# Adding the squares of g on GpSimd in a gated linear RNN layer, and one column of sums per batch on TensorE

## The chip, the cores and the metric

The kernel runs on one core of one Trainium2 chip. The metric is the device time of one execution in microseconds (us). Before the change three runs took 737.22, 739.3 and 739.83 us, median 739.3. A separate execution was recorded by the profiler; all rows below come from it.

## The reference, cut to what matters

The program is one decoder layer on x of shape 4 x 512 x 512 (batches, tokens, channels): a gated linear recurrence (called attention here), a block with 4 experts picked by the token's number, and a block with 8 experts of which each token takes two. Each of them works on the layer-normalised x and is added to x. The change lies in the first one only:

```python
i = jnp.einsum('bld,ed->ble', x, Wi)
f = jnp.einsum('bld,ed->ble', x, Wf)
gate = jax.nn.sigmoid(f)
i_in = jax.nn.silu(i) * (1.0 - gate)
_, o = jax.lax.associative_scan(combine, (gate, i_in), axis=1)   # o = gate * o_before + i_in
g = jnp.einsum('bld,ed->ble', x, Wg)
rms = jax.lax.rsqrt(jnp.mean(jnp.square(g), axis=-1, keepdims=True) + EPS)
out = g * rms * g_norm_weight * (o * jax.nn.sigmoid(o))
return jnp.einsum('ble,de->bld', out, Wo)
```

So for each token the squares of the 512 channels of g are summed, and the root of their mean scales the token's output row.

## The kernel before

The kernel writes each engine's program by hand; engines wait for each other by semaphores, and each runs its own list in order. No scheduler moves anything.

Attention is done batch by batch (b = 0 to 3, 512 tokens each), and inside a batch in four units (e = 0 to 3), one for each 128 channels. Channels lie on the partitions and the 512 tokens along the row. A unit is numbered u = 4b + e. Matrices are held as a high and a low part, so that each product takes three multiplications per 128 input channels (`three`, L561 to L563), twelve for a projection.

In a unit TensorE makes three projections into three PSUM banks, f, i and g (`units`). The others work behind it:

- ScalarE takes sigmoid of f (gate, L847) and of -f (L849), sigmoid of i (L855), splits a tile of the second block's weights (L856), then takes sigmoid of the scan's state (L863), copies the mixed product as the high part of `mixed_T` (L866), and squares g from PSUM (L868) into the one tile `gsq`.
- VectorE multiplies i by its sigmoid (L1039), by 1 - gate (L1044), runs the scan over the tokens (L1051), makes the low part of the ScalarE split (L1054), multiplies state, norm weight and sigmoid (L1057), multiplies by g (L1063, the mixed product), and subtracts the high part to get the low part of `mixed_T` (L1065). Behind unit 0 it takes the statistics of the next batch's x (L1009), behind unit 2 it normalises it (L1022). In batch 0 it also splits a weight matrix behind unit 0 and builds one-hot tables behind unit 1.
- TensorE sums the squares over channels: it uses blocks of `gsq` as weights and a column of ones, four multiplications into a PSUM bank (`square_sums`, L576). In the program these stand between the i and the g projection of the next unit, and for the last unit of a batch between the output projections. So the sums of four units are added up in PSUM.

In batches 0 and 1 ScalarE's list also holds passes that measure expert weights (L832), each followed by the start of the next load.

Between batches (`between`) TensorE turns the next batch's normalised x (L615), and multiplies the mixed product with Wo for four blocks of tokens (`out_chunks`). The first three quarters of the first block come before the sums of the last unit, the last quarter behind, since that needs the last unit's `mixed_T`. VectorE makes low parts of the turned x (L1027), the mean square from the sums (L1084), and, after GpSimd's power (L410), adds the scaled rows to x (L1092). GpSimd has almost nothing to do in this stage: two powers of 128x4 per batch (L406, L410).

The place where a batch ends and the next begins is called a seam below.

## Time and profile before

| | |
|---|---|
| median of 3 runs | 739.3 us (737.22 to 739.83) |
| span of the profiled execution, first to last instruction | 738.1 us (the page gives no other time for it) |
| PE busy | 620.2 us, 84% |
| DVE busy | 441.1 us, 60% |
| ACT busy | 277.8 us, 38% |
| POOL busy | 252.9 us, 34% |

PE is TensorE, PEld its weight load, DVE is VectorE, ACT is ScalarE, POOL is GpSimd. A row of a timeline gives the start within the span, the length, the engine, the line of the kernel, and what was written from what. A bracket gives the idle time in front of it and what ended it. The granted clock of TensorE is given as a share of 2.4 GHz: 1.00 is 2.4 GHz, 0.50 is 1.2 GHz. The attention stage takes the first 230 us or so, the 4-expert block runs to about 420 us, and the rest is the 8-expert block.

### The profile page before, as it was taken

Reading aid. Unit: us, or ns where it says so; the run is one execution under the profiler, and the core shown is the slowest. Engines: PE = TensorE matmul, PEld = TensorE weight load, DVE = VectorE, ACT = ScalarE, POOL = GpSimd, SP = SyncE. Lnnn points to the kernel's source line nnn. Section 1 sums busy time; section 2 is a strip of 40 time slices with the busy share of each in tenths; the row PEclk is TensorE's granted clock in tenths of the full one; section 3 lists DMA queues with packets and bytes.
Section 4 is the critical chain, followed back from the end, with each engine's and each line's share of the span. In section 5 each row is a group of like instructions: output and inputs, shape, how many; then the busy total and the mean of one; then the engine's idle time right before and its main releaser. Section 6 shows DMA issues by size and latency. Waiting matters only on the chain.

```text
span 738.1 us, 11515 instructions
## 1 busy us (share of the span) xinstructions
PE 620.2 (84%) x3103; PEld 433.3 (59%) x3104; DVE 441.1 (60%) x761; ACT 277.8 (38%) x403; POOL 252.9 (34%) x338
## 2 busy tenths in 40 slices
PE   2998999999993899888889702499999999999981
PEld 2777877888882677676778601255545545545540
DVE  6885466574554466777777299555555555555550
ACT  4554774542430235455444540322222222222220
POOL 1000000000002156557556462334444444444431
PEclk9999999999997899999999855699999999999997
DMA  8495982303113224555544480234444445554432
GB/s 300 147 339 178 388 287 94 133 0 118 52 58 99 72 87 152 181 179 170 212 159 143 143 334 22 57 56 77 82 82 80 84 82 85 85 85 85 84 59 28
DMA packets 42841, 95.27 MB, mean 129 GB/s; under 512 B 4416, under 2 KB 4416, under 8 KB 42560
## 3 DMA queue, kind: packets, MB, share of 16 engines
q0 software_dynamic: 13296, 35.40, 22.1%
q1 hardware_dynamic: 23184, 46.98, 18.4%
q10 hardware_dynamic: 6336, 12.58, 4.7%
q8 instruction: 13, 0.21, 0.1%
q14 instruction: 12, 0.10, 0.0%
HBM read 69.78 MB, written 25.17 MB: 129 GB/s over the span
## 4 chain that ended last, share of the span: by engine, by line
PE 51%; DVE 11%; issue 10%; POOL 9%; ACT 7%; DMA 4%; ACTq 1%; POOLq 0%; DVEq 0%
PE bank L561 15%; PE bank L562 14%; PE bank L563 14%; PE bank L701 5%; ACT attn_raw L832 3%; POOL x_rows L435 2%; POOL out_rows L456 2%; DMA out_rows<-y_rows,rows_to_scatter 2%; POOL rstd L446 2%; DMA out_rows<-x_rows,rows_to_scatter 1%; POOL x_rows_dram L463 1%; PE bank L576 1%; DMA x_rows<-x_rows_dram,rows_to_gather 1%; PE bank L723 1%; DVE scan_state L1057 1%
## 5 line engine op out<-in xcount | busy, mean ns | idle before, releaser
L528 POOL DMA_INDIRECT out_rows<-y_rows,rows_to_scatter x39 | 62.4, 1600 | 112.8 <-DVE y_rows L1460 84.0
L561 PE MATMUL bank<-x_norm_T,attn_w 128*128 128x512 f32 x192 | 77.7, 405 | 2.2 <-issue 2.2
L563 PE MATMUL bank<-x_norm_T,attn_w 128*128 128x512 f32 x192 | 76.0, 396 | 0.0
L562 PE MATMUL bank<-x_norm_T,attn_w 128*128 128x512 f32 x192 | 75.9, 395 | 0.0
L980 ACT ACTIVATE hidden<-hidden_pre 128x512 f32<-128x512 f32 x39 | 24.5, 629 | 112.6 <-DVE hidden_pre L1449 112.6
L561 PE MATMUL bank<-expert_w,hidden_T 128*128 x156 | 59.4, 381 | 5.5 <-issue 2.8
L561 PE MATMUL bank<-expert_w,x_T 128*128 x156 | 59.9, 384 | 2.3 <-DVE x_T L1437 2.3
L562 PE MATMUL bank<-expert_w,x_T 128*128 x156 | 59.9, 384 | 0.0
L563 PE MATMUL bank<-expert_w,x_T 128*128 x156 | 59.7, 383 | 0.0
L562 PE MATMUL bank<-expert_w,hidden_T 128*128 x156 | 59.1, 379 | 0.0
L563 PE MATMUL bank<-expert_w,hidden_T 128*128 x156 | 59.1, 379 | 0.0
L1437 DVE SCALAR_TENSOR_TENSOR x_T<-bank,x_T 128x512 f16<-128x512 f32 x39 | 27.0, 692 | 48.0 <-ACT x_T L973 48.0
L518 POOL DMA_INDIRECT x_rows<-x_rows_dram,rows_to_gather x39 | 41.4, 1061 | 30.9 <-POOL rows_to_gather L428 30.9
L1449 DVE SCALAR_TENSOR_TENSOR hidden_pre<-bank,undo,fc_bias_rows 128x512 f32<-128x512 f32 x39 | 29.3, 751 | 37.9 <-PE bank L563 37.9
L986 ACT ACTIVATE hidden_T<-bank,scales_i 128x512 f16<-128x512 f32 x39 | 26.8, 687 | 64.9 <-PE bank L701 64.9
L1457 DVE SCALAR_TENSOR_TENSOR y_rows<-bank,undo,fc_bias_rows 128x512 f32<-128x512 f32 x39 | 29.3, 751 | 33.6 <-PE bank L563 28.2
L701 PE MATMUL bank<-ident,x_norm 128*128 128x128 f32 x152 | 24.3, 284 | 23.5 <-ACT x_norm L909 14.4
L561 PEld LDWEIGHTS bank<-x_norm_T,attn_w 128*128 128x128 f32 x192 | 36.8, 192 | 9.6 <-issue 2.3
L563 PEld LDWEIGHTS bank<-x_norm_T,attn_w 128*128 128x128 f32 x192 | 36.8, 192 | 8.2
L562 PEld LDWEIGHTS bank<-x_norm_T,attn_w 128*128 128x128 f32 x192 | 37.0, 192 | 7.4
L406 POOL TENSOR_TENSOR rstd<-var_eps,minus_half 128x4 f32<-128x4 f32 x4 | 4.1, 1019 | 108.2 <-DVE var_eps L1017 108.2
L561 PE MATMUL bank<-ctx_w,x_norm_T 128*128 x76 | 34.4, 453 | 6.2 <-issue 4.7
(225 smaller groups left out, 1473.2 us busy)
## 6 DMA issues: line engine op xcount, KB each, us to landing
attn_raw<-in_expert_w ACTq DMA_DIRECT2D x12, 1024.0 KB, 8.9
ctx_stage<-in_expert_w SPq DMA_DIRECT2D x8, 1024.0 KB, 5.3
raw_even<-in_expert_w SPq DMA_DIRECT2D x6, 1024.0 KB, 5.4
ctx_stage<-in_ctxT SPq DMA_DIRECT2D x4, 1024.0 KB, 5.3
attn_raw<-in_expert_w SPq DMA_DIRECT2D x4, 1024.0 KB, 8.9
x_residual<-in_x SPq DMA_DIRECT2D x4, 1024.0 KB, 7.7
x_rows_dram<-x_residual SPq DMA_DIRECT2D x16, 256.0 KB, 2.2
fc_bias_rows<-in_fc_b SPq DMA_DIRECT2D x2, 2048.0 KB, 12.0
```

Of the source, the lines that this page charges most:

```text
L518: pool.indirect_dma_start(out=xg[:, k, :], out_offset=None, in_=x3_rows, in_offset=bass.IndirectOffsetOnAxis(ap=idx_in[:, k:k + 1], axis=0 ...
L528: pool.indirect_dma_start(out=out, out_offset=bass.IndirectOffsetOnAxis(ap=idx_out[:, k:k + 1], axis=0), in_=yb[:, k % 2, :], in_offset=No ...
L561: pe.matmul(dst, lhs_lo, rhs[0], start=(n == 0), stop=False)
L562: pe.matmul(dst, lhs_hi, rhs[0], start=False, stop=False)
L563: return pe.matmul(dst, lhs_hi, rhs[1], start=False, stop=last)
L701: last = pe.transpose(dst[:, c * P:(c + 1) * P], src[:, c * P:(c + 1) * P], ident[:, :])
L832: act.activation(raw[:, m % 4, :, :], raw[:, m % 4, :, :], ACT.Square, accum_out=sqs[:, m:m + 1]).then_inc(measured, 1)
L980: act.activation(hg[:, :], hb[:, :], ACT.Gelu).then_inc(hg_done, 1)
L986: act.activation(hgT[:, 0, :], ps_ht[:, :], ACT.Copy, scale=h_scale).then_inc(hgT_hi, 1)
L1437: dve.scalar_tensor_tensor(xgT[:, 1, :], ps_xt[:, :], X_SCALE, xgT[:, 0, :], ALU.mult, ALU.subtract).then_inc(xgT_lo, 1)
L1449: dve.scalar_tensor_tensor(hb[:, :], ps_h[:, :], undo[:, 0:1], one(bias1[:, ds(exp_in, 1), :]), ALU.mult, ALU.add).then_inc(hb_done, 1)
L1457: dve.scalar_tensor_tensor(yb[:, k1, :], ps_o[:, :], undo[:, 1:2], one(bias2[:, ds(exp_out, 1), :]), ALU.mult, ALU.add).then_inc(yb_done, 1)
```

## The change

Each unit's squares used to be summed over channels on TensorE. Now ScalarE writes the squares of unit 0 of a batch straight into a new tile `gacc` (its name in the rows is `g_squares_summed`), those of the other three into `gsq`; GpSimd adds `gsq` to `gacc` three times per batch (`add_squares`), and TensorE makes the four multiplications once per batch, on `gacc`. ScalarE squares before it copies the mixed product. At a seam VectorE makes two low parts of x before the mean square instead of one.

ScalarE's program in batch 2, from the scan of its first unit to the copy of its second, before:

```order
L863 ACTIVATE sigmoid_o<-scan_state 128x512 [waits go_done,state_done]
L866 ACTIVATE mixed_T<-mixed 128x512 [waits y_done,mixed_done]
L868 ACTIVATE g_squared<-bank 128x512 [waits ss_done]
L847 ACTIVATE gate<-bank 128x512 [waits state_done,f_done]
L849 ACTIVATE one_minus_gate<-bank 128x512 [waits inp_done]
L855 ACTIVATE sigmoid_i<-bank 128x512 [waits isig_done,i_done]
L856 ACTIVATE ctx_w<-ctx_stage 128x512
L863 ACTIVATE sigmoid_o<-scan_state 128x512 [waits go_done,state_done]
L866 ACTIVATE mixed_T<-mixed 128x512 [waits y_done,mixed_done]
L868 ACTIVATE g_squared<-bank 128x512 [waits ss_done]
```

and after (line numbers of the changed kernel; L870 is the sigmoid of the scan's state, L879 the copy of the mixed product):

```order
L870 ACTIVATE sigmoid_o<-scan_state 128x512 [waits go_done,state_done]
L874 ACTIVATE g_squares_summed<-bank 128x512 [waits ss_done,mixed_done]
L879 ACTIVATE mixed_T<-mixed 128x512 [waits y_done]
L854 ACTIVATE gate<-bank 128x512 [waits state_done,f_done]
L856 ACTIVATE one_minus_gate<-bank 128x512 [waits inp_done]
L862 ACTIVATE sigmoid_i<-bank 128x512 [waits isig_done,i_done]
L863 ACTIVATE ctx_w<-ctx_stage 128x512
L870 ACTIVATE sigmoid_o<-scan_state 128x512 [waits go_done,state_done]
L877 ACTIVATE g_squared<-bank 128x512 [waits gsq_added,mixed_done]
L879 ACTIVATE mixed_T<-mixed 128x512 [waits y_done]
```

The square has moved in front of the copy in each unit. It now waits for the mixed product where the copy did, and the first square of a batch has another tile.

GpSimd's program from its constants to the first operation behind attention, before (the loop runs twice):

```order
L401 AFFINE_SELECT before<-before 128x128
L406 TENSOR_TENSOR rstd<-var_eps,minus_half 128x4 [waits var1] x2
L414 UNCONDITIONAL_BRANCH
L410 TENSOR_TENSOR rms<-mean_square,minus_half 128x4 [waits ms_done]
L405 REGISTER_ALU
L406 TENSOR_TENSOR rstd<-var_eps,minus_half 128x4 [waits var1]
L414 REGISTER_ALU
L414 COMPARE_AND_BRANCH
L410 TENSOR_TENSOR rms<-mean_square,minus_half 128x4 [waits ms_done] x2
L467 TENSOR_TENSOR bounds<-bounds,minus_half 128x3 [waits bounds_done]
```

and after, batch 0, which stands in front of the loop (one pass of the loop and batch 3 are alike):

```order
L402 AFFINE_SELECT before<-before 128x128
L407 TENSOR_TENSOR rstd<-var_eps,minus_half 128x4 [waits var1]
L418 TENSOR_TENSOR g_squares_summed<-g_squares_summed,g_squared 128x512 [waits gsq_done]
L407 TENSOR_TENSOR rstd<-var_eps,minus_half 128x4 [waits var1]
L418 TENSOR_TENSOR g_squares_summed<-g_squares_summed,g_squared 128x512 [waits gsq_added,gsq_done] x2
L411 TENSOR_TENSOR rms<-mean_square,minus_half 128x4 [waits ms_done]
L425 UNCONDITIONAL_BRANCH
```

Three adds of 128x512 stand in front of each batch's power L411, and the power for the next batch's normalisation (L407) stands between the first and the second of them.

The diff:

```diff
--- before.py
+++ after.py
@@ -112,6 +112,7 @@
     wscale = at(d, "scale_of_matrix", [P, 2 * E3], f32)
     undo = at(d, "undo", [P, 2], f32)
     b1t = at(d, "fc1_bias_tile", [P, E3 * D // P], f32)
+    gacc = at(d, "g_squares_summed", [P, SEQ], f32)
 
 
 
@@ -216,7 +217,7 @@
         t_done = sem("t_done"); xT_hi = sem("xT_hi"); xT_lo = sem("xT_lo")
         f_done = sem("f_done"); i_done = sem("i_done"); g_done = sem("g_done"); ss_done = sem("ss_done")
         gate_done = sem("gate_done"); keep_done = sem("keep_done"); sigi_done = sem("sigi_done")
-        gsq_done = sem("gsq_done"); sigo_done = sem("sigo_done")
+        gsq_done = sem("gsq_done"); gsq_added = sem("gsq_added"); sigo_done = sem("sigo_done")
         isig_done = sem("isig_done"); inp_done = sem("inp_done"); state_done = sem("state_done")
         go_done = sem("go_done"); mixed_done = sem("mixed_done"); oT_hi = sem("oT_hi"); oT_lo = sem("oT_lo")
         ms_done = sem("ms_done"); rms_done = sem("rms_done"); y_done = sem("y_done"); x1_done = sem("x1_done")
@@ -409,13 +410,21 @@
                 pool.wait_ge(ms_done, b + 1)
                 pool.tensor_tensor(rms[:, :], ms[:, :], minus_half[:, :], ALU.pow).then_inc(rms_done, 1)
 
+            def add_squares(b, last):
+
+                for e in range(1, C):
+                    pool.wait_ge(gsq_done, C * b + e + 1)
+                    wait(pool, gsq_added, (C - 1) * b + e - 1)
+                    pool.tensor_tensor(gacc[:, :], gacc[:, :], gsq[:, :], ALU.add).then_inc(gsq_added, 1)
+                    if e == 1 and not last:
+                        root1(b + 1)
+                root_ms(b)
+
             root1(0)
-            root1(1)
+            add_squares(0, False)
             with pool.Fori(1, BATCH - 1) as b:
-                root_ms(b - 1)
-                root1(b + 1)
-            root_ms(BATCH - 2)
-            root_ms(BATCH - 1)
+                add_squares(b, False)
+            add_squares(BATCH - 1, True)
 
 
             def waited():
@@ -570,11 +579,11 @@
                                  (xT[:, 0, c, :], xT[:, 1, c, :]), c, c == C - 1)
                 return last
 
-            def square_sums(u, e):
-                pe.wait_ge(gsq_done, u + 1)
+            def square_sums(b):
+                pe.wait_ge(gsq_added, (C - 1) * (b + 1))
                 for t in range(TB):
-                    last = pe.matmul(ps_ss[:, t:t + 1], gsq[:, t * P:(t + 1) * P], ones[:, :],
-                                     start=(e == 0 and t == 0), stop=(e == C - 1), skip_group_check=True)
+                    last = pe.matmul(ps_ss[:, t:t + 1], gacc[:, t * P:(t + 1) * P], ones[:, :],
+                                     start=(t == 0), stop=True, skip_group_check=True)
                 last.then_inc(ss_done, 1)
 
             def units(b):
@@ -591,8 +600,6 @@
                         pe.wait_ge(raw_lo, 2)
                     wait(pe, isig_done, u)
                     project(ps_i, 1, e).then_inc(i_done, 1)
-                    if e > 0:
-                        square_sums(u - 1, e - 1)
                     if first(b) and e == 0:
                         pe.wait_ge(raw_lo, 3)
                     wait(pe, gsq_done, u)
@@ -644,7 +651,7 @@
                 turn_x(b, 1)
 
                 out_chunks(b - 1, 0, range(C - 1))
-                square_sums(C * b - 1, C - 1)
+                square_sums(b - 1)
                 out_chunks(b - 1, 0, (C - 1,))
                 turn_x(b, 2)
                 pe.wait_ge(row2_done, 1)
@@ -672,7 +679,7 @@
                 units(b)
             out_chunks(BATCH - 1, 0, range(C - 1))
             out_chunks(BATCH - 1, 1, range(C - 1))
-            square_sums(C * BATCH - 1, C - 1)
+            square_sums(BATCH - 1)
             out_chunks(BATCH - 1, 0, (C - 1,))
             out_chunks(BATCH - 1, 1, (C - 1,))
             for t in (2, 3):
@@ -862,10 +869,14 @@
                     wait(act, go_done, u)
                     act.activation(sig_o[:, :], state[:, :], ACT.Sigmoid).then_inc(sigo_done, 1)
                     act.wait_ge(mixed_done, u + 1)
+                    if e == 0:
+                        wait(act, ss_done, b)
+                        act.activation(gacc[:, :], ps_g[:, :], ACT.Square).then_inc(gsq_done, 1)
+                    else:
+                        wait(act, gsq_added, (C - 1) * b + e - 1)
+                        act.activation(gsq[:, :], ps_g[:, :], ACT.Square).then_inc(gsq_done, 1)
                     wait(act, y_done, TB * b)
                     act.activation(oT[:, 0, e, :], mixed[:, :], ACT.Copy).then_inc(oT_hi, 1)
-                    wait(act, ss_done, u)
-                    act.activation(gsq[:, :], ps_g[:, :], ACT.Square).then_inc(gsq_done, 1)
                     if isinstance(b, int) and u in MEASURES and MEASURES[u][1] is not None:
                         measure(MEASURES[u][1])
 
@@ -1080,7 +1091,7 @@
                             norm(b + 1)
 
             def mean_square(b):
-                dve.wait_ge(ss_done, C * (b + 1))
+                dve.wait_ge(ss_done, b + 1)
                 dve.tensor_scalar(ms[:, :], ps_ss[:, 0:TB], 1.0 / D, EPS, ALU.mult, ALU.add).then_inc(ms_done, 1)
 
             def residual(b, t):
@@ -1094,8 +1105,8 @@
 
             def between(b):
                 low_x(b, 0)
+                low_x(b, 1)
                 mean_square(b - 1)
-                low_x(b, 1)
                 residual(b - 1, 0)
                 low_x(b, 2)
                 residual(b - 1, 1)
```

## Rows read from the trace of the kernel before

**Rows 1.** Engines by stretch, batches 1, 3: length, busy PE PEld DVE ACT POOL, clock, DMA.
```profile
75.00:114.00 39.00, 37.86 (x180) 31.09 (x179) 23.44 (x38) 27.90 (x41) 1.01 (x1) 1.00 0.84 309
...
177.00:217.00 40.00, 40.00 (x190) 33.43 (x189) 22.05 (x29) 14.35 (x26) 0.00 (x0) 1.00 0.12 41
```

**Rows 2.** Timeline of PE, batch 2: start us, us, engine, line, operation, tiles, count.
```profile
161.63 0.39 PE L563 MATMUL bank<-x_norm_T,attn_w 128*128 128x512 f32 x1
...
161.86 0.94 PE L576 MATMUL bank<-ones_column,g_squared 128*128 128x1 f32 x8
...
162.67 0.49 PE L561 MATMUL bank<-x_norm_T,attn_w 128*128 128x512 f32 x1
```

**Rows 3.** Timeline of ACT, unit 10: sigmoid, copy, square; brackets: idle before, releaser.
```profile
152.95 0.60 ACT L855 ACTIVATE sigmoid_i<-bank 128x512 f32<-128x512 f32 x1 [0.78 <-PE bank L563]
...
158.46 0.63 ACT L866 ACTIVATE mixed_T<-mixed 128x512 fp32r<-128x512 f32 x1 [1.55 <-DVE mixed L1063]
...
159.00 0.58 ACT L868 ACTIVATE g_squared<-bank 128x512 f32<-128x512 f32 x1
```

**Rows 4.** Timeline of DVE, units 10 and 11.
```profile
159.13 0.69 DVE L1065 TENSOR_TENSOR mixed_T<-mixed,mixed_T 128x512 fp32r<-128x512 f32 x1 [0.70 <-ACT mixed_T L866]
...
159.74 1.91 DVE L1022 TENSOR_SCALAR x_norm<-x_norm,mean_var,rstd 128x512 f32<-128x512 f32 x4
...
162.69 0.69 DVE L1039 TENSOR_TENSOR scan_input<-bank,sigmoid_i 128x512 f32<-128x512 f32 x1 [1.04 <-ACT sigmoid_i L855]
...
166.85 0.69 DVE L1063 TENSOR_TENSOR mixed<-bank,scan_state 128x512 f32<-128x512 f32 x1
```

**Rows 5.** Timeline of PE, the end of batch 2.
```profile
168.24 0.39 PE L563 MATMUL bank<-attn_w,mixed_T 128*128 128x512 f32 x1
...
168.75 0.38 PE L576 MATMUL bank<-ones_column,g_squared 128*128 128x1 f32 x2
```

**Rows 6.** POOL by form (count, busy us, mean ns, idle) and timeline: large two-input operations.
```profile
L282 POOL TENSOR_TENSOR onehot_blocks<-block_of_choice_is,value_of_choice 128x936 f16<-128x936 f16 x2 | 5.3, 2669 | 12.9 <-DVE block_of_choice_is L1398 9.9 <-PE bank L759 3.0
...
434.10 8.15 POOL L500 TENSOR_TENSOR expert_w<-raw,expert_w 128x2048 f16<-128x2048 f32 x2 [4.98 <-ACT raw L943]
```

**Rows 7.** Timeline of DVE, routing of the last stage: one instruction, twice.
```profile
432.12 0.32 DVE L1365 SCALAR_TENSOR_TENSOR scratch<-scratch,expert_number 128x152 f32<-128x152 f32 x1
...
434.21 4.13 DVE L1365 SCALAR_TENSOR_TENSOR scratch<-scratch,expert_number 128x152 f32<-128x152 f32 x1
```

**Rows 8.** Timeline of POOL and of DVE in batch 0, a 128x4 power.
```profile
47.88 1.01 POOL L406 TENSOR_TENSOR rstd<-var_eps,minus_half 128x4 f32<-128x4 f32 x1 [38.85 <-DVE var_eps L1017]
...
48.60 0.69 DVE L1044 TENSOR_TENSOR scan_input<-scan_input,one_minus_gate 128x512 f32<-128x512 f32 x1
```

**Rows 9.** Timeline of DVE, batch 0: first multiply of units 1, 2 and 3.
```profile
37.67 0.67 DVE L1039 TENSOR_TENSOR scan_input<-bank,sigmoid_i 128x512 f32<-128x512 f32 x1
...
47.87 0.69 DVE L1039 TENSOR_TENSOR scan_input<-bank,sigmoid_i 128x512 f32<-128x512 f32 x1
...
56.03 0.69 DVE L1039 TENSOR_TENSOR scan_input<-bank,sigmoid_i 128x512 f32<-128x512 f32 x1
```

**Rows 10.** Timeline of ACT and PE at the end of batch 0.
```profile
64.43 1.08 ACT L877 ACTIVATE x_norm_T<-bank 128x512 fp32r<-128x512 f32 x2 [0.51 <-ACT attn_raw L832]
...
65.81 1.12 PE L615 MATMUL bank<-ident,x_norm 128*128 128x128 f32 x4 [1.86 <-DVE x_norm_T L1027]
```

**Rows 11.** Timeline of DVE, batch 1: first multiply of unit 7.
```profile
111.60 0.69 DVE L1039 TENSOR_TENSOR scan_input<-bank,sigmoid_i 128x512 f32<-128x512 f32 x1
```

**Rows 12.** Engines by stretch: the same work after the sums, batches 1 and 2.
```profile
119.70:124.12 4.42, 4.42 (x15) 3.45 (x14) 1.35 (x2) 0.60 (x1) 0.29 (x1) 0.61 0.00 0
...
170.79:173.65 2.86, 2.86 (x15) 2.30 (x14) 1.35 (x2) 0.60 (x1) 0.29 (x1) 1.00 0.25 93
```

**Rows 13.** Timelines of DVE and PE, the last unit of batch 3.
```profile
212.21 0.69 DVE L1039 TENSOR_TENSOR scan_input<-bank,sigmoid_i 128x512 f32<-128x512 f32 x1 [2.87 <-ACT sigmoid_i L855]
...
219.14 0.95 PE L576 MATMUL bank<-ones_column,g_squared 128*128 128x1 f32 x8
```

## The prediction

> **What bounds the kernel now.** I read three things in this order: the busy times of the engines by stretch, the timelines of TensorE, ScalarE and VectorE inside one unit and at the seams between batches, and the places where GpSimd and VectorE run side by side. Only the attention stage (the first 230 us or so) is touched by the change; what follows it starts when the attention is done and should just shift.
>
> Inside the units of batch 3 TensorE is busy for 40.00 of 40 us; in batch 1 for 37.86 of 39 us, while ScalarE has twice the work of batch 3 [rows 1]. So TensorE sets the pace of a unit in batches 2 and 3, and nearly does in batch 1. At the seams it is otherwise. The last projection of a batch is done long before its gated product is, and TensorE waits for ScalarE's square: its last useful multiplication starts at 168.24 and the sums at 168.75 [rows 5]. A seam is therefore timed by a chain through VectorE and ScalarE: the last unit's sigmoid, VectorE's first multiply (L1039), the scan, the mixed product, the square. From L1039 at 162.69 to the end of the mixed product, 166.85 + 0.69 = 167.54, is 4.85 us [rows 4]. I call that end M, and count what follows from it.
>
> **What is removed.** One set of sums starts at 161.86 and the next projection at 162.67, 0.81 us, and that first multiplication takes 0.49 where the others take 0.39: 0.9 us a set [rows 2]. Twelve of the sixteen sets stand between projections and go: 12 x 0.9 = 10.8 us of TensorE, 2.7 us in each batch. Whether it is time of the program depends on whether TensorE or the VectorE chain is late, so each batch is worked out by itself.
>
> **What is added, per unit.** (a) Order on ScalarE. The copy starts 158.46, the square 0.54 later [rows 3], and VectorE's low part (L1065) at 159.13, after the copy [rows 4]. With M at 158.43, just before the copy that waited for it, the low part starts at M + 0.70 and frees VectorE 0.61 later, at M + 1.31. With the square first the copy is 0.54 later, so is the low part, and VectorE is free at M + 1.85.
>
> (b) GpSimd's add, 128x512 with two inputs. No such add is in the trace. The nearest rows are the 128x2048 subtraction, 8.15 us for two, which is 1.99 ns per element and 1.02 us for 512; and the 128x936 product, 2.669 us, 2.85 ns per element and 1.46 us for 512 [rows 6]. I take 1.03, by the first, whose input is f32 as here. Square from M + 0.03 to M + 0.61, 0.05 us to pass on, add from M + 0.66 to M + 1.69.
>
> (c) The two engines together. While GpSimd ran its subtractions from 434.10, VectorE's L1365, which reads two SBUF tensors and had taken 0.32 us two microseconds before, took 4.13: it ended 0.2 us after GpSimd's instruction [rows 6, 7]. The other way, a 128x4 power on GpSimd from 47.88 to 48.89 did not hold up L1044, also of two SBUF inputs, which started at 48.60 and took its usual 0.69 [rows 8]. The new add is like the first case (full width, long), and the low part reads two SBUF tensors, the product and its high part. It would start at M + 1.24 and be held until M + 1.69, so VectorE is free at about M + 2.30 instead of M + 1.31: 1.0 us later in units 1, 2 and 3 of each batch, and 0.54 in unit 0, which has no add. That is the value I take; the other end is 0.54 everywhere. The Trainium skill (SBUF — State Buffer, Who interferes with whom) says it as a rule: "A DVE instruction with two SBUF inputs contends with a GpSimd instruction that reads SBUF", and the one that comes second waits for the whole of the first. By that rule every add costs the full 1.0 and the sum below stands; the trace agrees in rows 7 and shows an exception in rows 8; by the exception the sum is that of the second rival.
>
> (d) At a seam TensorE's sums follow the add, not the square: from M + 1.21 (168.75 - 167.54) to M + 1.74, 0.53 us later. The old cover, nine multiplications of the output projection, ends 2.7 us sooner because the sets are gone. GpSimd's queue holds nothing else here than the two small powers. VectorE does the second low part of x ahead of the mean square now, so TensorE's third turn of x waits for nothing new, and the mean square, moved behind it, is awaited by nobody on TensorE.
>
> **The sum, batch by batch.** Batch 0: VectorE works without a pause from the low part of a unit into the next L1039; the rows at 37.67, 47.87 and 56.03 show no wait [rows 9]. So every delay adds up: 0.54 (unit 0), 1.0 (unit 1), 1.0 (unit 2) = 2.54 at unit 3. The seam ends on TensorE's turn at 65.81, which waited for VectorE, which waited for ScalarE's copy at 64.43 [rows 10]; these hang on M of unit 3. Batch 0 is 2.5 us longer, and TensorE's 2.7 us buy nothing.
>
> Batch 1: the loop from one M to the next goes through ScalarE's passes that measure weights (its 27.90 us in rows 1) and stays. The last unit's L1039 at 111.60 shows no wait: the pass that normalises x stands right before it [rows 11]. One low part 1.0 later, and the sums 0.53: +1.5.
>
> Batch 2: unit 9's L1039 slips by the 0.54 of unit 8. For unit 10 the sigmoid waited 0.78 us for TensorE [rows 3]; TensorE is now 0.9 earlier, ScalarE is ready 0.54 later, so the sigmoid comes 0.24 to 0.36 earlier, say 0.3. L1039 of unit 11 waited 1.04 us [rows 4], so VectorE was free at 161.65; now 161.65 - 0.3 + 1.0 = 162.35, 0.34 earlier than before, though TensorE could have given 1.8. Sums: -0.34 + 0.53 = +0.2. TensorE's idle time there grows from 0.28 us (168.24 to 168.75 less the usual 0.23) to 0.28 + 2.7 + 0.2 = 3.2. After a shorter gap at the end of batch 1 the granted clock was 0.61 over the fifteen instructions that took 4.42 us; after this seam it was 1.00, and they took 2.86 [rows 12]. I add the difference, 1.56, once. At the end of batch 1 the slow clock is there already, so nothing is added; for batch 0 I add nothing either.
>
> Batch 3: no normalising, and L1039 waited 2.87 us [rows 13], so VectorE has room. Two sets lie before it: 212.21 - 1.8 + 4.85 = 215.26 = M, sums at M + 1.74 = 217.0 instead of 219.14: -2.1.
>
> Sum: 2.5 + 1.5 + 0.2 + 1.56 - 2.1 = +3.7 us. The page gives a span of 738.1 us; the median of the three runs is 739.3, so some 1.2 us lie around it. 738.1 + 3.7 = 741.8, and on the median 743.0.
>
> **Rivals.** (1) TensorE stays the bound: faster. If the add were short enough to end before the copy does (0.54 us, half of what rows 6 say) and no slow clock followed the seam, batches 2 and 3 would each give 2.7 - 0.5 = 2.2 and batches 0 and 1 nothing: 739.3 - 4.4 = 734.9. It decides from an add of about 0.5 us. For it: TensorE has no idle time in batch 3 [rows 1]. Against: the durations, and the unpaused VectorE of batch 0. Chance 0.10.
> (2) GpSimd doesn't hold VectorE at this shape, as in rows 8. Then 0.54 stands for 1.0: batch 0 gives 1.6, batch 1 gives 1.1, batch 2 -0.3 + 1.56, batch 3 -2.1: +1.9, 741.2. Chance 0.15.
> (3) The add takes 1.46, the upper end. 0.43 more at each step: two in batch 0 (0.86), two in batch 1 (0.86), two in batch 2 (0.86), one in batch 3 (0.43): +3.0 on 3.7, 746. One more slow stretch at a longer gap adds 1.56: 747.6. Chance 0.22.
> Something else that leaves the time as it is: 0.03. My own forecast: 0.50, between 741 and 745.
>
> **How the numbers follow.** This kernel's measurement can tell about 0.5%, 3.7 us, from no change, so the forecast lies on the line between same and slower; half of its chance goes to each side. Slower: 0.25 + 0.22 = 0.47. Same: 0.25 + 0.15 + 0.03 = 0.43. Faster: 0.10. The range is 738 to 748: it leaves out the first rival and little of the third's end.
>
> **What would show it.** GpSimd gets twelve adds; if they take 1.0 us, (b) holds. The low part L1065's counterpart shows 0.69 us in unit 0 and about 1.1 in units 1 to 3 if GpSimd holds it; 0.69 everywhere is the second rival. TensorE's idle time before the sums grows to 3 us or more at three seams, and the granted clock drops after the third too. Batch 3 alone gets shorter. The forecast is wrong if VectorE in batch 0 has pauses, if the sums no longer stand after an idle TensorE, or if the stages after the attention change by more than 1 us, in which I see no reason for it.

## The result, and the profile after

The changed kernel takes 745.64 us (median of 6 runs, 744.52 to 749.3); the kernel before took 739.26 beside it (6 runs). The ratio is 1.0098 with a 95% interval of [1.0067, 1.0129]: slower by about 7 us. The forecast was 743.0, with slower (0.47) just ahead of no change (0.43), and gave the third rival 746; its +3.7 us is about half of the measured difference. Ratios leave out executions in a slower state, of which experiments 2, 5 and 7 below have one each; their medians include it (without it they are 740.75, 740.78 and 736.30). The profiled execution has a span of 746.5 us against 738.1.

I read the profile after in the order of the prediction's steps. First the add and the low part, from the timelines of ScalarE, GpSimd and VectorE in unit 1 of the changed kernel (L877 is the square, L879 the copy, L418 the add, L1074 the mixed product, L1076 the low part):

```profile
42.26 0.69 DVE L1074 TENSOR_TENSOR mixed<-bank,scan_state 128x512 f32<-128x512 f32 x1
42.98 0.60 ACT L877 ACTIVATE g_squared<-bank 128x512 f32<-128x512 f32 x1 [1.54 <-DVE mixed L1074]
43.48 0.62 ACT L879 ACTIVATE mixed_T<-mixed 128x512 fp32r<-128x512 f32 x1
43.66 1.28 POOL L418 TENSOR_TENSOR g_squares_summed<-g_squares_summed,g_squared 128x512 f32<-128x512 f32 x1 [33.92 <-ACT g_squared L877]
44.13 1.36 DVE L1076 TENSOR_TENSOR mixed_T<-mixed,mixed_T 128x512 fp32r<-128x512 f32 x1 [1.18 <-ACT mixed_T L879]
45.42 0.46 DVE L1202 TENSOR_TENSOR onehot_blocks<-iota_row,slot 128x304 f16<-128x304 f32 x1
45.91 2.29 DVE L1204 TENSOR_TENSOR onehot_rows<-iota_row,slot 128x2048 f16<-128x2048 f32 x1
```

The mixed product ends at M = 42.95. The low part starts at M + 1.18 and takes 1.36 us where rows 4 have 0.69; it ends 0.5 us after the add, which ends at 44.94. VectorE is free for L1202 at M + 2.47; the prediction had M + 2.30. Unit 0 of each batch has no add, and there the low part takes 0.69, the smallest of its sixteen values. The rows are the twelve adds by form (busy us, mean ns, idle) and the sixteen low parts (ns: smallest, median, largest):

```profile
L418 POOL TENSOR_TENSOR g_squares_summed<-g_squares_summed,g_squared 128x512 f32<-128x512 f32 x12 | 15.4, 1285 | 181.0 <-ACT g_squared L877 181.0
...
L1076 DVE TENSOR_TENSOR mixed_T<-mixed,mixed_T x16: 692/1368/1473, 32.8 to 224.9; 128x512 fp32r<-128x512 f32 x16
```

An add takes 1.29 us; I had taken 1.03 from the first of rows 6, with 1.46 as the upper end.

To see where the time went I cut the attention in two kinds of pieces: the **units** of a batch, from the start of its first projection to the end of its last mixed product, and the **seam**, from there to the next batch's first projection. The units of the four batches before (stretch, length, busy time of PE, PEld, DVE, ACT, POOL, granted clock, DMA):

```profile
16.68:60.88 44.20, 41.83 (x197) 34.05 (x198) 38.01 (x66) 23.18 (x34) 1.01 (x1) 0.92 0.69 241
76.28:116.45 40.17, 39.03 (x186) 31.88 (x184) 25.74 (x41) 27.60 (x40) 1.01 (x1) 1.00 0.79 291
130.03:167.54 37.51, 37.51 (x182) 31.47 (x181) 25.73 (x41) 17.47 (x32) 1.01 (x1) 1.00 0.17 60
179.56:217.06 37.50, 37.50 (x178) 31.39 (x177) 21.36 (x28) 14.35 (x26) 0.00 (x0) 1.00 0.11 37
```

and after:

```profile
17.11:63.15 46.04, 40.75 (x177) 31.55 (x177) 39.23 (x66) 23.62 (x34) 3.60 (x3) 0.96 0.63 227
78.84:120.28 41.44, 37.12 (x162) 28.97 (x160) 27.28 (x41) 27.60 (x40) 3.62 (x3) 1.00 0.78 282
136.40:173.63 37.23, 35.86 (x162) 29.28 (x160) 27.09 (x41) 17.33 (x32) 3.61 (x3) 1.00 0.18 61
188.14:223.74 35.60, 35.60 (x159) 29.49 (x158) 22.71 (x28) 14.37 (x26) 2.58 (x2) 1.00 0.13 39
```

The units change by +1.84, +1.27, -0.28 and -1.90 us. In batch 0 the stretch up to the first mixed product took 15.10 us in the profiled execution before and 14.3 to 14.7 in all eleven others, so from here on I count batch 0 from the mixed product of its unit 0 to that of its unit 3: 29.10 us before (31.78 to 60.88) and 31.55 after (31.60 to 63.15), +2.45. In batch 2 TensorE now has 1.4 us of idle time that it did not have; in batch 3 it is still busy throughout and keeps its gain. The last mixed product of the attention ends at 223.74 instead of 217.06, 6.7 us later. The larger part of that was lost at the seams: +0.29, +2.54 and +2.49, from the end of one row's stretch to the start of the next. There TensorE shows this after the change (L585 are the sums):

```profile
118.51 0.39 PE L572 MATMUL bank<-attn_w,mixed_T 128*128 128x512 f32 x1
122.39 1.82 PE L585 MATMUL bank<-ones_column,g_squares_summed 128*128 128x1 f32 x8 [3.49 <-POOL g_squares_summed L418]
...
171.86 0.40 PE L572 MATMUL bank<-attn_w,mixed_T 128*128 128x512 f32 x1
175.74 1.05 PE L585 MATMUL bank<-ones_column,g_squares_summed 128*128 128x1 f32 x8 [3.48 <-POOL g_squares_summed L418]
```

The sums come at M + 2.11 at both (M is 120.28 and 173.63), and TensorE waits 3.5 us for the add. The stretch that follows, at seam 1 and at seam 2, shows the clock (columns as above):

```profile
122.39:129.30 6.91, 6.91 (x22) 5.88 (x23) 3.29 (x6) 0.61 (x2) 1.02 (x1) 0.51 0.16 60
...
175.74:180.50 4.76, 4.76 (x20) 4.04 (x21) 3.20 (x6) 0.61 (x2) 1.02 (x1) 0.64 0.21 81
```

Before, the same places read:

```profile
117.65:123.19 5.54, 5.54 (x23) 4.61 (x24) 2.95 (x6) 1.52 (x3) 1.01 (x1) 0.69 0.35 137
...
168.75:173.65 4.90, 4.90 (x27) 4.16 (x28) 2.92 (x6) 1.52 (x3) 1.01 (x1) 1.00 0.53 205
```

At seam 1 nearly all of 6.9 us ran at the level of 1.2 GHz, where before the fall covered about half of that; at seam 2, where it was 1.00, it is 0.64.

### The profile page after: what moved, and what is told of

It reads as the page before. It is cut to its first block, busy times and chain, and to the rows that moved or that the text cites. A ratio compares the mean times of both kernels' runs of the same rounds, so it can differ in the third digit from the quotient of the medians.

```text
span 746.5 us, 11357 instructions
## 1 busy us (share of the span) xinstructions
PE 616.4 (83%) x3007; PEld 424.8 (57%) x3008; DVE 449.1 (60%) x761; ACT 277.8 (37%) x403; POOL 271.4 (36%) x350
## 4 chain that ended last, share of the span: by engine, by line
PE 46%; DVE 15%; POOL 11%; issue 10%; ACT 6%; DMA 3%; POOLq 1%; ACTq 0%; DVEq 0%
PE bank L570 14%; PE bank L571 13%; PE bank L572 13%; PE bank L708 5%; POOL x_rows L444 2%; ACT attn_raw L839 2%; POOL out_rows L465 2%; POOL minus_mean_rstd L457 2%; DVE scan_state L1062 2%; DMA x_rows<-x_rows_dram,rows_to_gather 2%; POOL rstd L455 1%; POOL x_rows_dram L472 1%; DVE scan_state L1068 1%; DMA out_rows<-x_rows,rows_to_scatter 1%; DVE reductions L1364 1%
## 5 line engine op out<-in xcount | busy, mean ns | idle before, releaser
L418 POOL TENSOR_TENSOR g_squares_summed<-g_squares_summed,g_squared 128x512 f32<-128x512 f32 x12 | 15.4, 1285 | 181.0 <-ACT g_squared L877 181.0
L570 PE MATMUL bank<-expert_w,x_T 128*128 x156 | 60.8, 390 | 2.3 <-DVE x_T L1448 2.3
L571 PE MATMUL bank<-expert_w,x_T 128*128 x156 | 60.9, 390 | 0.0
L572 PE MATMUL bank<-expert_w,x_T 128*128 x156 | 60.6, 389 | 0.0
L708 PE MATMUL bank<-ident,x_norm 128*128 128x128 f32 x152 | 23.9, 280 | 22.9 <-ACT x_norm L920 13.7
```

What stands on the lines that cost most here:

```text
L418: pool.tensor_tensor(gacc[:, :], gacc[:, :], gsq[:, :], ALU.add).then_inc(gsq_added, 1)
L570: pe.matmul(dst, lhs_lo, rhs[0], start=(n == 0), stop=False)
L571: pe.matmul(dst, lhs_hi, rhs[0], start=False, stop=False)
L572: return pe.matmul(dst, lhs_hi, rhs[1], start=False, stop=last)
L708: last = pe.transpose(dst[:, c * P:(c + 1) * P], src[:, c * P:(c + 1) * P], ident[:, :])
```

## The experiments

The table has the pieces of each kernel's profiled execution (us), the end of the last mixed product against that of the kernel before, and the ratio of the timed runs to it.

| kernel | batch 0, units of batch 1, 2, 3 | seam 0, 1, 2 | end | ratio |
|---|---|---|---|---|
| before | 29.1, 40.2, 37.5, 37.5 | 15.4, 13.6, 12.0 | | |
| changed | 31.6, 41.4, 37.2, 35.6 | 15.7, 16.1, 14.5 | +6.7 | 1.0098 [1.0067, 1.0129] |
| 1 copy first | 30.8, 41.2, 36.5, 35.6 | 15.8, 16.3, 15.0 | +5.9 | 1.0105 [1.0058, 1.0152] |
| 2 square first alone | 30.2, 40.7, 37.5, 37.5 | 16.7, 11.9, 11.9 | +1.4 | 1.0029 [0.9999, 1.0059] |
| 3 early square | 28.8, 39.4, 35.6, 35.6 | 16.0, 13.0, 11.4 | -5.3 | 0.9879 [0.9841, 0.9917] |
| 4 before, early square | 28.7, 39.4, 37.5, 37.5 | 16.3, 13.0, 11.6 | -0.6 | 0.9979 [0.9952, 1.0005] |
| 5 filled seam | 31.5, 41.4, 37.2, 35.6 | 15.7, 13.0, 12.9 | +2.4 | 1.0040 [1.0015, 1.0064] |
| 6 write only | 30.2, 40.7, 36.5, 35.6 | 16.1, 14.5, 14.5 | +2.9 | 1.0091 [1.0059, 1.0122] |
| 7 short add | 30.2, 40.7, 36.4, 35.6 | 16.0, 13.7, 12.1 | -0.1 | 1.0004 [0.9971, 1.0038] |
| 8 shadow add | 30.7, 41.2, 37.5, 37.5 | 16.6, 12.0, 12.0 | +2.6 | 1.0059 [1.0033, 1.0084] |
| 9 early square, filled | 28.8, 39.4, 35.6, 35.6 | 16.1, 10.3, 10.7 | -7.9 | 0.9845 [0.9819, 0.9872] |
| 10 changed, filled | 31.6, 41.4, 37.2, 35.6 | 16.0, 12.4, 12.4 | +1.3 | 1.0002 [0.9975, 1.0030] |

The pieces of units repeat well: batch 3 takes 35.6 in every kernel with one set of sums, and batch 0 takes the same to 0.03 us in the changed kernel and experiments 5 and 10, whose units are alike. The seams repeat less, since the clock falls in some executions and not in others (seam 1 is 11.9 and 12.0 in experiments 2 and 8, whose seams are those of the kernel before or nearly so, and 13.6 in that kernel itself, 1.6 more). So I argue from the pieces first and check by the ratios.

**1, copy first.** The order on ScalarE as before, the adds as changed.

```
 act.wait_ge(mixed_done, u + 1)
+wait(act, y_done, TB * b)
+act.activation(oT[:, 0, e, :], mixed[:, :], ACT.Copy).then_inc(oT_hi, 1)
 if e == 0:
...
-wait(act, y_done, TB * b)
-act.activation(oT[:, 0, e, :], mixed[:, :], ACT.Copy).then_inc(oT_hi, 1)
```

> The changed kernel with the old order on ScalarE: the copy of the mixed product first, the square second. The adds on GpSimd and the sums once per batch stay. Then the low part starts before the add does, and takes its usual 0.69 us in every unit; VectorE is free 0.6 us behind the copy as before the change. The seam keeps its wait: square, add (1.29 us), sums, so TensorE still idles some 3 us at three seams. Theory 1 (VectorE delayed by the order and held by the add costs about 1.2 us a unit in batch 0, slow clock behind longer gaps the rest): batch 0 gets back 2 to 2.5 us, batch 1 about 1; the slow stretches stay. About 742, 3 to 4 below the changed kernel, still 2 to 3 above the one before. Theory 2 (the order is harmless, all of the loss is the add in front of the sums at the seams): no change from the changed kernel, 745 to 746. Theory 3 (order and hold are all of it): back to before or below it, 737 to 739.

Measured: no change from the changed kernel within the intervals; batch 0 gave 0.7 us back, not 2 to 2.5. The number is the one that my second theory named, but the timelines of VectorE and GpSimd show another reason than "the order is harmless":

```profile
43.21 0.69 DVE L1076 TENSOR_TENSOR mixed_T<-mixed,mixed_T 128x512 fp32r<-128x512 f32 x1 [0.70 <-ACT mixed_T L873]
43.74 1.31 POOL L418 TENSOR_TENSOR g_squares_summed<-g_squares_summed,g_squared 128x512 f32<-128x512 f32 x1 [34.17 <-ACT g_squared L879]
43.82 1.57 DVE L1202 TENSOR_TENSOR onehot_blocks<-iota_row,slot 128x304 f16<-128x304 f32 x1
...
54.74 1.32 POOL L418 TENSOR_TENSOR g_squares_summed<-g_squares_summed,g_squared 128x512 f32<-128x512 f32 x1 [4.88 <-ACT g_squared L879]
54.83 2.89 DVE L1033 TENSOR_SCALAR x_norm<-x_norm,mean_var,rstd 128x512 f32<-128x512 f32 x4
```

The low part starts ahead of the add and is unheld, as I had said. The add then holds what VectorE does next: a table that takes 0.46 in the changed kernel takes 1.57, and the normalising pass, 1.91 in rows 4, takes 2.89. I had overlooked that the add has to meet some instruction as long as VectorE has no pause. And at the seams the square comes later here, so the sums do too.

**2, square first alone.** The kernel before with these two instructions of ScalarE exchanged, no adds.

```
 act.wait_ge(mixed_done, u + 1)
+wait(act, ss_done, u)
+act.activation(gsq[:, :], ps_g[:, :], ACT.Square).then_inc(gsq_done, 1)
 wait(act, y_done, TB * b)
 act.activation(oT[:, 0, e, :], mixed[:, :], ACT.Copy).then_inc(oT_hi, 1)
-wait(act, ss_done, u)
-act.activation(gsq[:, :], ps_g[:, :], ACT.Square).then_inc(gsq_done, 1)
```

> The kernel before with one edit: ScalarE squares first and copies second. Sums stay on TensorE sixteen times, GpSimd adds nothing. Theory 1: the copy, the low part and with it VectorE are 0.54 us later in each unit; in batch 0, where VectorE has no pause, 0.54 for three units is 1.6 us, batch 1 about 0.5; at the seam the sums come 0.54 earlier, so the gaps shrink. 739.3 + 1 to 2 = 740 to 741.5; low part 0.69 us in every unit. Theory 2 (order is harmless or helps at the seams): 738 to 739.3. Theory 3 (the order alone is the loss): 743 or more.

Measured 741.47 us, 2 above before, with an interval that just touches no change. Batches 0 and 1 grow by 1.1 and 0.5 us and batches 2 and 3 not at all: the order alone costs what is late on a busy VectorE and nothing elsewhere. I expected 1.6 and 0.5. The theory that the order is harmless is refuted by the pieces, and so is the one that it is all.

**3 and 4, early square.** The square stands right behind the sigmoid of the scan's state, ahead of the wait for the mixed product; in experiment 3 with the adds, in 4 in the kernel before with sums on TensorE. The mixed product and the next projection wait for it, as all three use one bank.

```
 act.activation(sig_o[:, :], state[:, :], ACT.Sigmoid).then_inc(sigo_done, 1)
-act.wait_ge(mixed_done, u + 1)
+act.wait_ge(g_done, u + 1)
...
+act.wait_ge(mixed_done, u + 1)
...
 dve.wait_ge(g_done, u + 1)
+dve.wait_ge(gsq_done, u + 1)
...
 wait(pe, gsq_done, u)
+wait(pe, mixed_done, u)
 project(ps_g, 2, e).then_inc(g_done, 1)
```

> The changed kernel with the square taken ahead of ScalarE's wait for the mixed product: it needs only the projection, and stands right behind the sigmoid of the scan's state. The mixed product then waits for the square, since both read the same bank; the next projection into that bank waits for both. The add now runs while ScalarE sits in the wait for the mixed product, and ends about when the copy does. Theory 1: the low part is no longer held (0.69 us in most units), the sums at a seam wait for nothing of GpSimd, TensorE's 2.7 us a batch come free in batches 2 and 3, and the slow stretches shrink back: 732 to 735. If the add now holds VectorE's product L1068 (two SBUF inputs and running at that time) instead of the low part, half of that is lost: 737 to 739. Theory 2 (TensorE's removed sums buy nothing anywhere): 739 or above.

> The kernel before with the square in the same early place, and nothing else: sums on TensorE sixteen times, no adds on GpSimd. It tells how much of the third kernel's gain is the place of the square and how much the adds. Theory 1: the sums at the seams follow the low part instead of the square, some 0.5 to 1 us earlier at each seam, and ScalarE is free for the next unit 0.5 earlier: 736 to 737.5, some 3 above the kernel with adds and the early square. Theory 2 (the adds are worth nothing in any place): equal to the third kernel within 1 us.

Measured 729.62 us with the adds, below what I expected, and 736.85 without. The timelines of experiment 3 in unit 1:

```profile
41.29 0.75 DVE L1070 SCALAR_TENSOR_TENSOR scan_state<-scan_state,gnorm_column,sigmoid_o 128x512 f32<-128x512 f32 x1
41.82 1.34 POOL L418 TENSOR_TENSOR g_squares_summed<-g_squares_summed,g_squared 128x512 f32<-128x512 f32 x1 [32.79 <-ACT g_squared L878]
42.07 0.69 DVE L1077 TENSOR_TENSOR mixed<-bank,scan_state 128x512 f32<-128x512 f32 x1
43.47 0.69 DVE L1079 TENSOR_TENSOR mixed_T<-mixed,mixed_T 128x512 fp32r<-128x512 f32 x1 [0.70 <-ACT mixed_T L881]
```

The add runs from 41.82 to 43.16, beside the mixed product, which reads one operand from a PSUM bank and one from SBUF and takes its usual 0.69; then VectorE waits for the copy anyway. The low part starts 0.3 us behind the add and is free. So the same adds that cost the changed kernel 7 us gain here. Batches 2 and 3 become 1.9 us shorter each, which experiment 4 does not have: this is TensorE's removed sums. Batches 0 and 1 become 0.35 and 0.7 us shorter in both, which is the place of the square. The theory that the removed sums buy nothing anywhere is refuted.

**5, filled seam.** Fifteen multiplications that nobody reads fill TensorE's wait at each seam.

```
 out_chunks(b - 1, 0, range(C - 1))
+pe.wait_ge(keep_done, C * b)
+pe.wait_ge(gate_done, C * b)
+for n in range(15):
+    pe.matmul(ps_f[:, :], attw[:, 0, 0, n % C, 0:P], attw[:, 1, 0, n % C, :], start=True, stop=True)
 square_sums(b - 1)
```

> The changed kernel with 15 multiplications of 128x512 that nobody reads, into an idle bank, at each of the three seams, between the first three quarters of the output block and the sums. They take 15 x 0.23 = 3.5 us and fill the gap of 3.6 us in which TensorE waits for the last add; the sums start when they did. Theory S (behind the longer gap TensorE runs slow for twice as long at seams 0 and 1, and newly at seam 2, and this costs 1.6 us each at seams 1 and 2): the granted clock stays 1.00 at seams 1 and 2, the time from the last mixed product of a batch to the next batch's first projection falls from 16.1 to about 14.5 and from 14.5 to about 12.9, seam 0 stays (VectorE sets it): 742 to 743. Rival (the seam is set by the chain through VectorE and ScalarE, so the clock there costs nothing): seams as in the changed kernel, 745 to 746.

TensorE at seam 1 (timeline), and the stretch behind it (columns as above):

```profile
119.23 3.56 PE L657 MATMUL bank<-attn_w 128*128 128x512 f32 x15
122.85 1.05 PE L585 MATMUL bank<-ones_column,g_squares_summed 128*128 128x1 f32 x8
```

```profile
122.85:129.30 6.45, 6.45 (x36) 5.54 (x37) 4.16 (x8) 1.52 (x3) 1.02 (x1) 1.00 0.16 63
```

The sums start at M + 2.14 (M is 120.71), as in the changed kernel, so the add is as late as there. But the clock is 1.00, the sums take 1.05 instead of 1.82, and TensorE gets through 36 instructions in 6.45 us where it did 22 in 6.91. Seam 1 loses 3.2 us and seam 2 1.6, the units and seam 0 stay, and the time falls to 741.45, as the theory of the slow clock said. This prices the slow clock of the changed kernel: 3.2 us at seam 1, of which the kernel before paid 1.6 too in its profiled execution, and 1.6 at seam 2, where it paid none. So 3.2 of the 5.3 us lost at the seams are slow clock. What is left of seams 1 and 2 is 12.9 us, 0.9 more than 12.0, and that is the later sums (M + 2.11 against M + 1.21). The rival, that the chain through VectorE and ScalarE sets the seam, falls for seams 1 and 2.

**6, write only.** Each add becomes three fills that read nothing, so the sums hold the squares of unit 0 alone. GpSimd's loop over the batches is written out.

```
-pool.tensor_tensor(gacc[:, :], gacc[:, :], gsq[:, :], ALU.add).then_inc(gsq_added, 1)
+n = 2 * ((C - 1) * b + e - 1)
+pool.memset(gsq[:, :], 0.0).then_inc(written, 1)
+pool.wait_ge(written, n + 1)
+pool.memset(gsq[:, :], 1.0).then_inc(written, 1)
+pool.wait_ge(written, n + 2)
+pool.memset(gsq[:, 0:P], 2.0).then_inc(gsq_added, 1)
```

> The changed kernel with each add replaced by three fills of GpSimd (128x512, 128x512 and 128x128 values), about as long as an add, which write one tile and read none; so the sums hold the squares of unit 0 alone. Theory H (VectorE is held because both engines read SBUF): the low part takes its usual 0.69 us in all units, from the square of each unit VectorE is free 0.6 us sooner than in the changed kernel, batch 0 and batch 1 get back about 1 and 0.6 us, the seams keep their wait and their slow clock: 743 to 744. Rival (any work of GpSimd holds VectorE): low part 1.3 us as in the changed kernel, 745 to 746. Rival 2 (the hold is the whole loss): 739.

GpSimd in unit 1 (timeline) and the sixteen low parts:

```profile
43.92 0.52 POOL L419 MEMSET g_squared<- 128x512 f32 x1 [35.05 <-ACT g_squared L882]
44.50 0.53 POOL L421 MEMSET g_squared<- 128x512 f32 x1
45.08 0.21 POOL L423 MEMSET g_squared<- 128x128 f32 x1
```

```profile
L1081 DVE TENSOR_TENSOR mixed_T<-mixed,mixed_T x16: 691/692/694, 33.1 to 221.1; 128x512 fp32r<-128x512 f32 x16
```

From the start of the first fill to the end of the last, 43.92 to 45.29, are 1.37 us, about as long as an add, and no low part is held; that of unit 1 starts at 44.41, among the fills. The hold needs an instruction of GpSimd that reads. The Trainium skill says so (SBUF — State Buffer, Who interferes with whom): a VectorE instruction with two SBUF inputs contends with a GpSimd instruction that reads SBUF and not with one that only writes it; here 1.37 us in the median against 0.69 agrees. Batches 0 to 3 give back 1.34, 0.76, 0.77 and 0 us against the changed kernel, the price of the hold in each. With the 1.10 and 0.51 us that the order cost in experiment 2, batches 0 and 1 come to 2.44 and 1.27, and the changed kernel lost 2.45 and 1.27 there. The time, 743.27, is in the range of that theory, but the ratio, 1.0091 against 1.0098, does not tell this kernel from the changed one; the pieces and the low parts decide here.

**7, short add.** The adds cover 128 of 512 columns: `gacc[:, 0:P]` and `gsq[:, 0:P]` in place of the whole rows.

> The changed kernel with adds of 128 of the 512 columns (three quarters of the squares of units 1 to 3 are left out). Theory: the length of the add is what costs, both in the hold and in the gap in front of the sums. An add of about 0.35 us ends before the low part would start, so the low part takes 0.69, and the sums come about 0.95 us sooner at each seam; with the shorter gap seams 1 and 2 lose most of their extra slow clock: seams 13 to 14.5 and 12 to 13. Batches 2 and 3 keep TensorE's gain. 738 to 740. Rival (the fixed cost of an instruction of GpSimd and of its two semaphores is what costs): 744 to 746.

The twelve adds (ns: smallest, median, largest):

```profile
L418 POOL TENSOR_TENSOR g_squares_summed<-g_squares_summed,g_squared x12: 452/458/466, 44.4 to 217.7; 128x128 f32<-128x128 f32 x12
```

They take 0.458 us, the units are those of the fills of experiment 6, and the seams come down to 13.7 and 12.1. The time is that of the kernel before, 736.66 against 737.57, somewhat below what I expected. The length of the add costs, not the fact of having one. The new order of the low parts of x at a seam, which belongs to the change, was not run by itself. It stands here too, and seam 2 takes 12.1 us against 12.0 before, with the sums 0.1 later (M + 1.30 against M + 1.21), so it can cost little there.

**8, shadow add.** The kernel before with the twelve adds beside it, onto a tile that GpSimd first fills with zeros; their sum is read by nobody, and the square waits for the last add before it writes its tile again.

```
+wait(act, gsq_added, (C - 1) * b + max(e - 1, 0))
 act.activation(gsq[:, :], ps_g[:, :], ACT.Square).then_inc(gsq_done, 1)
...
+pool.tensor_tensor(gacc[:, :], gacc[:, :], gsq[:, :], ALU.add).then_inc(gsq_added, 1)
```

> The kernel before, unchanged on TensorE and ScalarE's order (copy first, sums sixteen times), with GpSimd's twelve adds beside it, whose result nobody reads. It prices the adds as load on VectorE alone, without the gap in front of the sums. From the changed kernel with the old order I expect that the add holds whatever VectorE reads next from SBUF (there the table of 128x304, 0.47 to 1.57 us, and the normalising pass, 1.92 to 2.89): units of batch 0 about 1 us longer, batch 1 about 1, batches 2 and 3 nothing, since VectorE has pauses there; seams as before. 740 to 741.5. Rival (adds that nobody waits for cost nothing): 738 to 739. Rival 2 (the hold is the whole of the loss): 745.

Measured 742.41, slower by 0.6%, though TensorE does exactly what it did. Batches 0 and 1 are 1.6 and 1.0 us longer, 2 and 3 the same: batch 0 grows by 0.6 more than I expected, and the time lies a little above my range. VectorE and GpSimd in its timelines:

```profile
44.35 1.62 POOL L418 TENSOR_TENSOR g_squares_summed<-g_squares_summed,g_squared 128x512 f32<-128x512 f32 x1 [35.47 <-ACT g_squared L880]
44.35 0.47 DVE L1203 TENSOR_TENSOR onehot_blocks<-iota_row,slot 128x304 f16<-128x304 f32 x1
44.85 3.26 DVE L1205 TENSOR_TENSOR onehot_rows<-iota_row,slot 128x2048 f16<-128x2048 f32 x1
...
55.22 2.87 DVE L1034 TENSOR_SCALAR x_norm<-x_norm,mean_var,rstd 128x512 f32<-128x512 f32 x4
```

The large table L1205 takes 3.26 us where its counterpart L1204 in the changed kernel took 2.29, and the normalising pass 2.87. This is the hold by itself, with no seam in it.

**9 and 10, filled with work that is needed.** Nine multiplications of the second output block go ahead of the sums at seams 1 and 2, in experiment 9 on top of the early square, in experiment 10 in the changed kernel. Seam 0 is written out by itself with the old order, since that block's bank is in use there; at the others `b` is a register, by which the code tells them apart.

```
 out_chunks(b - 1, 0, range(C - 1))
+if not isinstance(b, int):
+    out_chunks(b - 1, 1, range(C - 1))
 square_sums(b - 1)
...
-out_project(b - 1, 1)
+out_chunks(b - 1, 1, range(C) if isinstance(b, int) else (C - 1,))
```

> The kernel with adds and the early square, and at seams 1 and 2 nine multiplications of the second output block moved ahead of the sums (the last three stay behind); seam 0 keeps its order, since that block's bank is still in use there. The early square left 1.8 us of idle TensorE at seam 1 and 0.3 at seam 2, and one slow stretch at seam 1, which cost 1.6 at the same place in the kernel before. Nine multiplications are 9 x 0.23 = 2.1 us of work that had to be done anyway. Theory (what is left at seam 1 is TensorE's idle time and the slow clock behind it): seam 1 from 13.0 to 10.5 or 11.5, seam 2 from 11.4 to 11.1; 2 to 3 below the early square, 726.5 to 728. Rival (VectorE's turn of x sets the seam by now): seam 1 only loses the slow stretch or nothing, 729 to 730.

> The changed kernel with the same nine multiplications ahead of the sums at seams 1 and 2, all else as it was (square first, copy second, adds held against the low part). Of TensorE's gap of 3.6 us it fills 2.1 with work that is needed, so 1.5 us stay. Theory: the gap shrinks to one that the kernel before had at seam 1 (1.1 us with a slow stretch of 3.4 us behind it), so seam 1 comes from 16.1 to 12.5 or 13.5 and seam 2 from 14.5 to 11.5 or 12.5; some 4 to 5 less than the changed kernel, 740 to 742, and still not below the kernel before, since VectorE's delay in batches 0 and 1 stays (3 us). Rival (the seams are the whole of the loss): 739 or below.

Seam 1 of experiment 9, and of experiment 10 (timelines of TensorE):

```profile
117.16 0.39 PE L572 MATMUL bank<-attn_w,mixed_T 128*128 128x512 f32 x1
117.39 1.03 PE L585 MATMUL bank<-ones_column,g_squares_summed 128*128 128x1 f32 x8
```

```profile
120.93 0.39 PE L572 MATMUL bank<-attn_w,mixed_T 128*128 128x512 f32 x1
122.76 1.25 PE L585 MATMUL bank<-ones_column,g_squares_summed 128*128 128x1 f32 x8 [1.44 <-POOL g_squares_summed L418]
```

In experiment 9 the wait is gone; seam 1 is 2.7 us shorter than in experiment 3 and seam 2 0.7, and 726.69 us is the fastest version of all, 1.55% below the kernel before. In experiment 10 1.44 us of waiting remain, the seams come down as expected, the units stay those of the changed kernel, and the time is level with the kernel before (739.66 against 738.73): a little better than I expected, and the pieces still show the 3.7 us of batches 0 and 1.

## Why the prediction was right, and what was mis-sized

The time that the prediction gave lies 2.6 us below the measured one. Its mechanisms were found in the runs, all but one step on the clock, and two of its sizes were off in opposite directions.

| step | predicted | measured |
|---|---|---|
| batch 0, from the mixed product of unit 0 to that of unit 3 | +2.54 | +2.45 |
| batch 1, units | +1.0 | +1.27 |
| batch 2, units | -0.34 | -0.28 |
| seam 0 | 0 | +0.29 |
| seam 1 | +0.53 | +2.54 |
| seam 2 | +0.53 + 1.56 | +2.49 |
| batch 3, to its sums | -2.1 | -1.9 |

The steps (a) and (c), the order and the hold, stand as mechanisms. The low part takes 0.69 in unit 0 and 1.37 in the median, experiment 6 shows that reading is what holds it, and 0.69 everywhere, the second rival's sign, is refuted. The close fit in batch 0, +2.45 against +2.54, is partly luck. The order was put at 0.54 in each of three units, 1.6 us in all, and experiment 2 measures 1.10; the hold was put at 0.45 in each of two units, 0.9 in all, and experiment 6 measures 1.34. By the times of the mixed products in experiment 2 the order costs 0.5 us in the steps to units 1 and 3 and only 0.15 in the step to unit 2. In the kernel before VectorE has two small pauses in that step. The first multiply, at 47.87, starts right behind the end of ScalarE's sigmoid of i (47.84), and the product behind the scan waits for the sigmoid of the state; between them they took up the other 0.33 us. The timelines of ScalarE and VectorE:

```profile
47.23 0.61 ACT L855 ACTIVATE sigmoid_i<-bank 128x512 f32<-128x512 f32 x1
47.63 0.16 DVE L1017 TENSOR_SCALAR var_eps<-mean_var 128x4 f32<-128x4 f32 x1
...
51.41 0.75 DVE L1057 SCALAR_TENSOR_TENSOR scan_state<-scan_state,gnorm_column,sigmoid_o 128x512 f32<-128x512 f32 x1 [0.28 <-ACT sigmoid_o L863]
```

I had read [rows 9], which hold only the first multiply of each unit, as showing no pause at all. Pauses of VectorE in batch 0 were one of my signs against the forecast; these are short, and the sum of batch 0 hardly shows them because the hold was sized too small.

The size of (b) was off: 1.29 us instead of 1.03. That moves VectorE from M + 2.30 to M + 2.47, and (d), the sums, from M + 1.74 to M + 2.11, since the add also starts 0.12 later than I had it. That is 0.4 us of the 2.5 that each of seams 1 and 2 costs.

The step that failed is the clock in the sum of batch 1: "At the end of batch 1 the slow clock is there already, so nothing is added". It is there already in [rows 12], but its time is not fixed: with TensorE idle for 3.5 us instead of 1.1 the slow part doubled, and experiment 5 puts it at 3.2 us where the kernel before had paid about 1.6. Nor is it there in every execution: in experiment 8, where TensorE has the program of the kernel before, the clock is 1.00 behind a wait of 2.13 us at the same place. The sum took one profiled execution for the rule. Of the 3.1 us by which the steps of the table miss, 2.0 are at seam 1. At seam 2 the price of 1.56 from [rows 12] was right: experiment 5 gives 1.6.

By the experiments the pieces add up. The order costs 1.6 us (experiment 2, batches 0 and 1), the hold 2.9 (the changed kernel against experiment 6), the slow clock 3.2 more than before and the later sums 1.9 (experiment 5, seams 1 and 2), and seam 0 is 0.3 longer; the removed sums give back 3.0 in batches 2 and 3. That is +6.9 us, the sum of the measured column.

The outcome lies between my forecast and the third rival, and so does the add (1.29 between 1.03 and 1.46). That rival's slow stretch came too, at a place that I had excluded. The first rival named the add's length as what decides, and experiment 7 agrees: with an add of 0.46 us the kernel is level with that before. It is not 4 us faster, as that rival had it: the order alone costs 1.6 us in batches 0 and 1, where the rival put nothing, and batch 2 gives 1.1 us where it put 2.2.

One of my signs against the forecast was that the stages after the attention change by more than 1 us. In the profiled executions they are 1.7 us longer, but that sign was too strict: over the twelve kernels this rest, which no edit touches, goes from 513.5 (experiment 3) to 523.1 us (experiment 5). It stays open why the two early kernels, with 513.5 and 515.6, have the shortest: their ratios give 8.9 and 11.4 us where the attention in the profile gives 5.3 and 7.9. For experiment 6 the ratio gives 3.8 us more than the attention, for experiments 1 and 8 some 1.8. One profiled execution does not settle either.

## What to carry to other kernels

Work moved to an idle engine has to be placed, not only counted: look for the stretch in which the engine that it would hold (here VectorE) waits anyway or reads one of its operands from PSUM, and have the moved work's input ready there. When a chain that ends a stage gets longer, price TensorE's wait twice, as a wait and as the slow clock behind it, also where a slow stretch stands already in one profiled execution, and look for work that is needed anyway to fill it. Undoing one half of a change can move the cost to the next instruction instead of removing it, so read the neighbours before calling that half harmless.

## What I had not expected of the hardware

The normalising pass on VectorE, which reads one tile and two columns of scalars, is held by GpSimd's add like an instruction with two tiles: 2.89 and 2.87 us in experiments 1 and 8 against 1.91 in [rows 4]. It works the other way too: in experiment 8 the add that started together with a VectorE table (L1203, both at 44.35) took 1.62 us instead of 1.29.

From the adds of 128 and 512 columns, (1285 - 458) / 384 is 2.15 ns per column and 0.18 us for what is fixed, close to the first of the two rates of [rows 6].

The length of TensorE's wait alone does not tell whether the clock falls. At seam 1 the kernel before waited 1.10 us and fell to 1.2 GHz; with the square first (experiment 2) TensorE waited 1.59 us at the same place and did not, and neither did it in experiment 8 behind 2.13 us. The rows of the three, each with the second multiplication of the next output block (0.63 us at the lower level, 0.39 and 0.40 at the higher):

```profile
117.65 1.05 PE L576 MATMUL bank<-ones_column,g_squared 128*128 128x1 f32 x8 [1.10 <-ACT g_squared L868]
...
120.22 0.63 PE L562 MATMUL bank<-attn_w,mixed_T 128*128 128x512 f32 x1
```

```profile
120.31 1.05 PE L576 MATMUL bank<-ones_column,g_squared 128*128 128x1 f32 x8 [1.59 <-ACT g_squared L866]
...
123.07 0.40 PE L562 MATMUL bank<-attn_w,mixed_T 128*128 128x512 f32 x1
```

```profile
121.82 1.05 PE L587 MATMUL bank<-ones_column,g_squared 128*128 128x1 f32 x8 [2.13 <-ACT g_squared L880]
...
124.18 0.39 PE L573 MATMUL bank<-attn_w,mixed_T 128*128 128x512 f32 x1
```

What makes the difference stays open here.
